# Two graph-attention layers: a reordered stretch between the layers, and signs written two chunks at a time

## What was changed

ScalarE writes the signs of chunks c and c + 1 with one instruction of 128x2048 when c is even, and nothing when c is odd; it waits until both slots are free, and then raises the count by two. In the narrow start, the first two cuts of the steep values stand ahead of the first signs. The last tile's epilogue in layer 0 stands directly behind the last tile, inside the branch. The centring of part 2, the sums of squares of parts 0 and 1 and the squares of the weights move into the loop over the 16 groups of features. The squares of parts 2 and 3 (groups 8 to 15) are no longer made by ScalarE over a whole part and reduced by VectorE, but as in layer 0: a square of the turned features, two products with `pair_mean`, and a small VectorE write for each group. The square root and the inverse of layer 1 are done in two pieces.

```diff
--- before.py
+++ after.py
@@ -67,6 +67,8 @@
 
     NORM_PARTS = [(BLOCKS * a // 8, BLOCKS * b // 8) for a, b in ((0, 2), (2, 4), (4, 7), (7, 8))]
     LAST = len(NORM_PARTS) - 1
+    SUMMED = NORM_PARTS[1][1]
+    EARLY = NORM_PARTS[LAST][0]
     GROUP = 4
     VB = BLOCKS // VALUE_PARTS
     GROUPS = BLOCKS // GROUP
@@ -167,7 +169,6 @@
         norm_ready = sem("norm_ready")
         centred = sem("centred")
         squared = sem("squared")
-        var_ready = sem("var_ready")
         thr_rows_ready = sem("thr_rows_ready")
         steep_scaled = sem("steep_scaled")
         shallow_scaled = sem("shallow_scaled")
@@ -363,7 +364,7 @@
                 src = turn[g % 2][:, 0:2 * P]
                 here = slice(2 * (g % 2), 2 * (g % 2) + 2)
                 ins = nc.scalar.activation(hT[:, here, :].rearrange("p a b -> p (a b)"), src, ACT.Relu)
-                if l == 0:
+                if l == 0 or g * GROUP >= SUMMED:
                     ins = nc.scalar.activation(sqT[:, here, :].rearrange("p a b -> p (a b)"), src, ACT.Square)
                 ins.then_inc(hT_ready, 1)
 
@@ -372,19 +373,17 @@
                 cols, sd, wT, dT = small[l]
 
                 for g in range(2 * l, GROUPS):
-                    if l == 1 and g == 7:
-                        square(LAST)
-                    if l == 1 and g == 11:
-                        act.wait_ge(var_ready, 1)
-                        nc.scalar.activation(cols[:, 1, :], cols[:, 0, :], ACT.Sqrt).then_inc(std_ready, 1)
+                    if l == 1 and g * GROUP == EARLY:
+                        act.wait_ge(feat_read, GROUPS + EARLY // GROUP)
+                        nc.scalar.activation(cols[:, 1, 0:EARLY], cols[:, 0, 0:EARLY], ACT.Sqrt).then_inc(std_ready, 1)
                     features(l, g)
 
                 act.wait_ge(norm_done, l + 1)
                 nc.scalar.activation(one_col[:, 4:5], turn[0][:, 2 * P:2 * P + 1], ACT.Sqrt, scale=F / 2.0
                                      ).then_inc(norm_ready, 1)
-                if l == 0:
-                    act.wait_ge(feat_read, GROUPS)
-                    nc.scalar.activation(cols[:, 1, :], cols[:, 0, :], ACT.Sqrt).then_inc(std_ready, 1)
+                act.wait_ge(feat_read, GROUPS * (l + 1))
+                b0 = EARLY if l == 1 else 0
+                nc.scalar.activation(cols[:, 1, b0:], cols[:, 0, b0:], ACT.Sqrt).then_inc(std_ready, 1)
                 act.wait_ge(exp_args, l + 1)
                 d = sd[:, :, 1]
                 nc.scalar.activation(cols[:, 2, :], d, ACT.Exp, bias=one_col[:, 1:2], scale=1.0)
@@ -392,17 +391,22 @@
                 nc.scalar.activation(scale_a[:], cols[:, 4, :], ACT.Exp)
                 nc.scalar.activation(cols[:, 5, :], cols[:, 5, :], ACT.Exp).then_inc(factors_ready, 1)
                 def signs(k, c):
+                    if c % 2:
+                        return
                     n = l * TILES * CHUNKS + k * CHUNKS + c
                     if not (l == 0 and isinstance(k, int) and n < SIGN_SLOTS):
-                        act.wait_ge(chunk_packed, n - (SIGN_SLOTS - 1))
+                        act.wait_ge(chunk_packed, n + 1 - (SIGN_SLOTS - 1))
                     act.nop(nofuse=True)
-                    nc.scalar.activation(sign[:, c % SIGN_SLOTS, :], thresholds[:, c * CHUNK:(c + 1) * CHUNK],
-                                         ACT.Sign, bias=s_row[:, bass.ds(k, 1)]).then_inc(sign_ready, 1)
-
+                    slot = c % SIGN_SLOTS
+                    nc.scalar.activation(sign[:, slot:slot + 2, :].rearrange("p a b -> p (a b)"),
+                                         thresholds[:, c * CHUNK:(c + 2) * CHUNK],
+                                         ACT.Sign, bias=s_row[:, bass.ds(k, 1)]).then_inc(sign_ready, 2)
 
                 def first_signs(*chunks):
                     for c in chunks:
                         act.wait_ge(thr_loaded[c], 16 * (l + 1))
+                        if c % 2 == 0:
+                            act.wait_ge(thr_loaded[c + 1], 16 * (l + 1))
                         signs(0, c)
 
                 def cut_steep_narrow(v):
@@ -426,18 +430,18 @@
 
                 def start(narrow):
                     act.wait_ge(thr_rows_ready, l + 1)
-                    first_signs(0, 1)
                     if narrow:
                         cut_steep_narrow(0)
                         cut_steep_narrow(1)
-                        first_signs(2)
+                        first_signs(0)
                         cut_steep_narrow(2)
-                        first_signs(3)
+                        first_signs(1)
                         cut_steep_narrow(3)
                     else:
                         for n in range(len(WIDE_CUTS)):
                             cut_steep_wide(n)
-                        first_signs(2, 3)
+                        first_signs(0, 1)
+                    first_signs(2, 3)
                     first_signs(4, 5)
                     read_words(0)
                     first_signs(6, 7)
@@ -526,7 +530,6 @@
                     tiles(False)
                 scaled_sums(TILES - 1, 1, True)
                 if l == 0:
-                    square(2)
                     features(1, 0)
                     features(1, 1)
                 negative_exp(TILES - 1)
@@ -585,7 +588,7 @@
                     for q in range(2):
                         mm = pe.matmul(feat[g % 2][:, q * w:(q + 1) * w], hT[:, 2 * (g % 2) + q, :],
                                        wpair.rearrange("p a b -> p (a b)"), start=True, stop=True)
-                    for q in range(2 if l == 0 else 0):
+                    for q in range(2 if l == 0 or g * GROUP >= SUMMED else 0):
                         mm = pe.matmul(feat[g % 2][:, 2 * (w + q):2 * (w + q) + 2], sqT[:, 2 * (g % 2) + q, :],
                                        pair_mean[:], start=True, stop=True)
                     mm.then_inc(feat_done, 1)
@@ -602,7 +605,7 @@
                 pe.wait_ge(thr_ready, l + 1)
                 pe.transpose(acc[0][0:BLOCKS, 0:P], cols[:, 7, :], identity[:]).then_inc(thr_turned, 1)
 
-                pe.wait_ge(inv_ready, l + 1)
+                pe.wait_ge(inv_ready, 1 + 2 * l)
                 for b in range(BLOCKS):
                     mm = pe.matmul(acc[1][0:1, 0:F], inv_std[:, b:b + 1], xs[:, b, :], start=(b == 0),
                                    stop=(b == BLOCKS - 1))
@@ -715,10 +718,10 @@
                 dve.wait_ge(squared, h + 1)
                 link(nc.vector.tensor_reduce(cols[:, 0, b0:b1], scratch[1][1][:, b0:b1, :], AX.X, ALU.add))
 
-            def invert_std(l):
-                dve.wait_ge(std_ready, l + 1)
-                nc.vector.reciprocal(inv_std[:], small[l][0][:, 1, :]).then_inc(inv_ready, 1)
-                dve.wait_ge(inv_ready, l + 1)
+            def invert_std(l, n, b0, b1):
+                dve.wait_ge(std_ready, n)
+                nc.vector.reciprocal(inv_std[:, b0:b1], small[l][0][:, 1, b0:b1]).then_inc(inv_ready, 1)
+                dve.wait_ge(inv_ready, n)
 
             def copy_turned_weights(l):
                 dve.wait_ge(wt_done, l + 1)
@@ -758,37 +761,42 @@
                     nc.vector.tensor_copy(powers[:], powers_f[:])
                     dve.wait_ge(params_in, 16 * 5)
                     copy_turned_weights(0)
-                square_weights(l)
                 if l == 0:
+                    square_weights(0)
                     pair_weights(0)
-                else:
-                    sum_squares(2)
 
                 for g in range(GROUPS):
-                    if l == 1 and g == 6:
-                        centre(3)
-                    if l == 1 and g == 9:
-                        sum_squares(3)
-                        nc.vector.tensor_scalar(cols[:, 0, :], cols[:, 0, :], 1.0 / F, EPS, ALU.mult, ALU.add
-                                                ).then_inc(var_ready, 1)
-                    if l == 1 and g == 13:
-                        invert_std(1)
+                    if l == 1 and g == 15:
+                        invert_std(1, 2, 0, EARLY)
                     dve.wait_ge(feat_done, GROUPS * l + g + 1)
                     here = slice(GROUP * g, GROUP * (g + 1))
                     src = feat[g % 2][:, 0:GROUP * (F + 2)].rearrange("p (b c) -> p b c", b=GROUP)
                     nc.vector.tensor_copy(xs[:, here, :], src[:, :, 0:F])
                     ins = nc.vector.tensor_copy(sd[:, here, :], src[:, :, F:F + 2])
-                    if l == 0:
+                    if l == 0 or g * GROUP >= SUMMED:
                         ins = nc.vector.tensor_scalar(cols[:, 0, here],
                                                       feat[g % 2][:, GROUP * (F + 2):GROUP * (F + 3)], EPS,
                                                       None, ALU.add)
                     ins.then_inc(feat_read, 1)
+                    if l == 1 and g == 1:
+                        centre(2)
+                    if l == 1 and g == 3:
+                        sum_squares(0)
```

(23 more changed lines are left out.)

## The computation

```python
def layer(x, adj, W, a, slope):           # slope 0.2 in layer 0, 0.01 in layer 1
    h = jnp.maximum(_layernorm(x), 0.0)
    Wh = h @ W
    e = (Wh @ a[:64])[:, None] + (Wh @ a[64:])[None, :]
    e = jax.nn.leaky_relu(e, negative_slope=slope)
    attention = softmax(jnp.where(adj > 0, e, -9e15), axis=1)   # -1e12 in layer 1
    return x + jax.nn.elu(attention @ Wh)
```

## The kernel as it stood

| | |
|---|---|
| median of 3 runs | 1423.67 us (1422.08 to 1426.74) |
| profiled execution's own time, and its span | 1422.18 us, 1420.5 us |
| busy: PE, ACT, DVE, POOL | 1351.3, 1255.7, 1155.0, 527.7 us |
| granted clock of TensorE over the span | 0.97 |
| granted clock, 760 to 800 us and 800 to 840 us | 0.83 and 0.66 |
| sign instruction of 128x1024, 1024 of them | 1143 ns each, 1085.8 us together |
| eight signs in a row, in a tile of layer 1 | 8.42 us |
| start of the steep product of two tiles in layer 1 | 1006.94 and 1016.03 us |

### Profiler output for the unedited kernel

How to read it: one execution, slowest core, us unless ns; L and a number is a source line. 1 busy time by engine, 2 the same in 40 slices (tenths; PEclk the granted TensorE clock), 3 DMA queues, 4 the chain that set the end, 5 groups by cost and what they waited for, 6 DMA issues and landing times.

```text
span 1420.5 us, 79476 instructions
## 1 busy us (share of the span) xinstructions
PE 1351.3 (95%) x29250; PEld 1339.9 (94%) x29250; DVE 1155.0 (81%) x4210; ACT 1255.7 (88%) x1749; POOL 527.7 (37%) x1031
## 2 busy tenths in 40 slices
PE   8599999999999999999996769999999999999998
PEld 7499999999999999999996669999999999999998
DVE  3888988988988889898887687777777777777776
ACT  3688999999999999999993499999999999999994
POOL 2136656655666566566551001111111111111112
PEclk9699999999999999999998779999999999999999
DMA  8679999999999999999993210000000000000000
GB/s 184 181 119 189 199 193 206 203 200 194 205 199 203 200 197 202 199 203 198 197 193 81 93 41 7 6 7 7 7 7 7 7 7 7 7 7 6 7 7 11
DMA packets 116720, 156.21 MB, mean 110 GB/s; under 512 B 47744, under 2 KB 48128, under 8 KB 116672
## 3 DMA queue, kind: packets, MB, share of 16 engines
q0 software_dynamic: 74224, 136.09, 53.2%
q1 hardware_dynamic: 41872, 17.39, 4.8%
q10 hardware_dynamic: 576, 2.10, 0.4%
HBM read 285.48 MB, written 4.26 MB: 204 GB/s over the span
## 4 chain that ended last, share of the span: by engine, by line
PE 91%; DVE 4%; issue 2%; DMA 1%; ACT 1%; SPq 0%; POOL 0%; DVEq 0%; ACTq 0%; POOLq 0%
PE acc_steep L641 35%; PE acc_shallow L641 34%; PE pack L626 20%; PE feat L586 1%; DMA thresholds<-threshold 1%; PE turn L560 1%; DVE work L949 0%; DVE steep_values L859 0%; PE feat L589 0%; DMA a_cols<-in_L_gnn_a 0%; DVE late L707 0%; DVE adj_in L846 0%; DVE packed_adj L846 0%; ACT steep_values L411 0%; DVE late L716 0%
## 5 line engine op out<-in xcount | busy, mean ns | idle before, releaser
L399 ACT ACTIVATE sign<-thresholds,s_row 128x1024 bf16<-128x1024 f32 x1024 | 1085.8, 1143 | 15.0 <-DMA thresholds<-threshold 12.0
L641 PE MATMUL acc_steep<-steep_values,work 128*128 128x130 f16 x8192 | 567.2, 221 | 10.7 <-DVE work L949 8.6
L641 PE MATMUL acc_shallow<-shallow_values,work 128*128 128x130 f16 x8192 | 559.2, 220 | 2.3 <-issue 2.3
L641 PEld LDWEIGHTS acc_steep<-steep_values,work 128*128 128x128 fp8e4 x8192 | 485.9, 98 | 13.0 <-issue 10.2
L641 PEld LDWEIGHTS acc_shallow<-shallow_values,work 128*128 128x128 fp8e4 x8192 | 480.7, 97 | 2.6 <-issue 2.5
L626 PE MATMUL pack<-powers,sign 128*128 128x8 bf16 x8192 | 440.1, 166 | 11.8 <-issue 9.3
L626 PEld LDWEIGHTS pack<-powers,sign 128*128 128x128 bf16 x8192 | 386.6, 96 | 10.6 <-issue 10.6
L295 POOL DMA_DIRECT2D adj_in<-in_adj x512 | 289.2, 567 | 149.7 <-PE pack L626 65.0
L310 POOL TENSOR_SCALAR e_mid<-e_mid 128x64 f32<-128x64 f32 x128 | 75.2, 588 | 619.4 <-DVE e_mid L989 619.3
L626 PE MATMUL pack<-powers,adj_in 128*128 128x8 bf16 x4096 | 265.6, 166 | 10.4 <-issue 8.6
L626 PEld LDWEIGHTS pack<-powers,adj_in 128*128 128x128 bf16 x4096 | 246.3, 96 | 13.8 <-issue 13.6
(11 more groups left out here) (171 smaller groups left out, 714.3 us busy)
## 6 DMA issues: line engine op xcount, KB each, us to landing
adj_in<-in_adj POOLq DMA_DIRECT2D x512, 256.0 KB, 7.5
thresholds<-threshold SPq DMA_DIRECT2D x16, 512.0 KB, 6.9
packed_adj<-in_x_turned ACTq DMA_DIRECT2D x4, 512.0 KB, 5.8
x_in<-in_x SPq DMA_DIRECT2D x64, 32.0 KB, 5.3
x_after_layer<-x_out SPq DMA_DIRECT2D x64, 32.0 KB, 4.1
x_in<-x_after_layer SPq DMA_DIRECT2D x64, 32.0 KB, 1.8
out_x<-x_out SPq DMA_DIRECT2D x64, 32.0 KB, 1.5
adj_in<-x_after_layer POOLq DMA_DIRECT2D x2, 512.0 KB, 7.8
```

The costliest lines, as they stand in the source:

```text
L399: nc.scalar.activation(sign[:, c % SIGN_SLOTS, :], thresholds[:, c * CHUNK:(c + 1) * CHUNK], ACT.Sign, bias=s_row[:, bass.ds(k, 1)]).then_ ...
L641: mm = pe.matmul(acc[w][:, 0:values.shape[2] * C1], work[:, w, b, :], values[:, b, :, :].rearrange("p t c -> p (t c)"), start=(b == 0), st ...
```

## A guess before measuring

The prediction took TensorE as the limit in the steady tiles. Savings of 1.8 us (layer 0 start) and 2.3 us (layer 1 start), all else zero, gave 1423.7 - 4.1 = 1419.5 us, range 1413.5 to 1425.

## Measured

Faster: a run takes 0.73% less time than it did.

| | before | changed |
|---|---|---|
| median | 1425.2 us (4 runs, 1422.08 to 1428.1) | 1412.57 us (4 runs, 1408.77 to 1418.09) |
| ratio to before | | 0.9927, 95% interval 0.9903 to 0.995 |
| second measurement, ten runs | 1422.77 us | 1414.2 us; ratio 0.9948, 0.9927 to 0.997 |
| the profiled execution's own time, its span | 1422.18, 1420.5 us | 1418.09, 1416.4 us |

The changed kernel is faster: by 10.4 us in the first measurement (7.1 to 13.8) and by 7.4 us in the second (4.3 to 10.4). These gains, and those further down, are the ratio on record applied to the time of the kernel before; it is not the quotient of the two medians, which lie 12.6 and 8.6 us apart. The forecast was 4.2 us. The two profiles differ by 4.1 us, but the profiled execution was the slowest of the four of the changed kernel, so its span is no measure of the gain.

The account below looks back on a forecast made before the run.

Parts of the forecast that it names:

- The two starts: Each layer's start: narrow cuts no longer behind signs awaiting the threshold load; 1.8 us saved in layer 0, 2.3 in layer 1.
- one reserve: Layer 1's start: signs of tile 1 then limit TensorE, so only 2.3 of VectorE's 3.59 us wait counted as saved.
- Signs of two chunks in one instruction (pairs): Steady tiles: pairs land 0.2 to 0.5 us ahead of their pack, so no stall and no gain.
- the strongest way to the slow side: Tiles of both layers: pair 0.15 us too late once a tile, about 19 us over 128 tiles, giving 1438 us.
- estimate of 0.05 to 0.1 us saved a pair: ScalarE's signs: two chunks in one instruction save 0.05 to 0.1 us a pair, which TensorE does not need.
- The stretch between the layers: Between layer 0 and layer 1: earlier epilogue and moved work counted as zero, give or take 4 us.
- the 7 us: Between the layers: starting the last epilogue earlier removes some 7 us before the last rows are stored, but isn't kept.

## Looking back

### Why the prediction was right in direction and too small

**The main cause.** The first two cuts of the steep values (ScalarE's part in splitting them into two 16-bit parts) no longer stand behind signs that wait for the thresholds' load. In the kernel before, ScalarE's first sign waited 5.02 us for that load in layer 0 and 6.60 us in layer 1, and VectorE waited for the cut behind it. With that order alone the kernel took 1416.97 us for 1422.77, ratio 0.9953 (0.9933 to 0.9973); with everything of the change but that order it took 1422.55 us for 1422.52, ratio 0.9993 (0.9978 to 1.0008). The whole change gave 0.9927 (0.9903 to 0.995) and, measured again, 0.9948 (0.9927 to 0.997). What follows rests on eight profiles: the kernel before, the changed kernel twice, and one each of the kernels with one part of the change alone or with all but one part.

**The two starts, predicted at 1.8 us (layer 0) and 2.3 us (layer 1): right mechanism, sizes near, one reserve too large.** VectorE's waits for the first cut, 1.84 and 3.59 us, fell to none. In the four profiles with the old order this wait was 1.84 to 3.22 us in layer 0 and 2.01 to 4.19 us in layer 1. From the end of the features to the first steep product, less this wait, they took 30.6 to 31.2 us in layer 0 and 27.7 to 28.1 us in layer 1; the four profiles with the cuts first took 30.9 to 31.1 us and 27.5 to 27.9 us with no wait. So the start became shorter by the wait, long or short. In layer 0, kernels with single signs took 33.1 us with the old order and 31.1 us with the cuts first (means of two profiles each). In layer 1, over all eight profiles, it was 31.4 us with the old order and 27.8 us with the new one (means of four), so 3.6 us. Of the 3.59 us the prediction held 1.3 us back, since signs were to limit TensorE in the first tile. What was given back was 0.6 us: tile 0 of layer 1 took 12.4 us for 11.8 us, again by means of four. Clock and signs share it. The kernel before, TensorE in tile 0 of layer 1 (timeline):

```profile
834.09 1.03 PE L641 MATMUL acc_steep<-steep_values,work 128*128 128x130 f16 x8
834.91 0.40 PE L626 MATMUL pack<-powers,sign 128*128 128x8 bf16 x8
835.17 0.95 PE L641 MATMUL acc_steep<-steep_values,work 128*128 128x130 f16 x8
835.96 0.34 PE L626 MATMUL pack<-powers,sign 128*128 128x8 bf16 x8
836.16 0.63 PE L641 MATMUL acc_steep<-steep_values,work 128*128 128x130 f16 x8
```

The changed kernel, the same place:

```profile
830.32 1.03 PE L644 MATMUL acc_steep<-steep_values,work 128*128 128x130 f16 x8
831.14 0.40 PE L629 MATMUL pack<-powers,sign 128*128 128x8 bf16 x8
831.40 0.94 PE L644 MATMUL acc_steep<-steep_values,work 128*128 128x130 f16 x8
832.18 0.34 PE L629 MATMUL pack<-powers,sign 128*128 128x8 bf16 x8
832.38 0.63 PE L644 MATMUL acc_steep<-steep_values,work 128*128 128x130 f16 x8
```

Eight products with their packs come every 1.08 us at 1.2 GHz (granted clock 0.50 from 832 to 835 us, before) and every 0.67 us at 2.4 GHz (1.00 from 836.2 to 838.8 us). Before, the product began at 831.93 us and had three such groups at the low clock ahead of the one in which it rose; in the changed kernel it began at 827.08 us and had four. One more group at 0.41 us is half of the 0.8 us that tile 0 grew by between these two profiles; another 0.27 us is one late pack (in the changed kernel the group at 833.05 us was followed by the next at 833.99 instead of 833.72). In the second profile of the changed kernel four groups ran at the low clock as well, and three packs came late, by 0.28, 0.09 and 0.60 us. The last of them:

```profile
829.80 0.34 PE L629 MATMUL pack<-powers,sign 128*128 128x8 bf16 x8 [0.44 <-ACT sign L401]
```

Counted like this, late packs cost this product 0.27, 0.97, 0.59 and 0 us in the four profiles with the cuts first, and 0, 0, 0 and 0.71 us with the old order. The number of groups at the low clock scatters too: with the stretch alone it was three and the tile took 11.24 us, with the pairs alone six and it took 12.49 us. So the signs did limit the first tile, as predicted, but by some 0.3 us in the mean and not by 1.3 us; the other 0.3 us lie in the clock and in the shallow product.

**Signs of two chunks in one instruction (pairs), predicted to bring nothing in the steady tiles: held, but a gain elsewhere was missed.** From tile 1 of layer 1 to the last shallow product all eight profiles show 566.30 or 566.31 us, while pairs took ScalarE's busy time from 98.77 to 92.99 us in 100. Layer 0 from tile 1 on took 682.0 us in the mean with pairs and with single signs. So the strongest way to the slow side, a pair that comes 0.15 us late once a tile, did not happen in the steady tiles. The prediction's estimate of 0.05 to 0.1 us saved a pair was low. Back to back, single signs start every 1.04 us (eight in 8.42 us, the last of them 1.14 us long) and pairs every 1.9 us (two in 3.90 us), which is 0.18 us less a pair. What was missed lies in tile 0 of layer 0, where ScalarE's program blocks between the signs of chunks 4 and 5: with pairs it took 15.0 us (mean of four profiles, 14.73 to 15.35), with single signs 16.5 us (mean of four, 15.69 to 17.11). Its steep product took 8.92 to 9.26 us with pairs and 9.71 to 9.91 us with single signs, 0.76 us between the means and no overlap. The rest of the tile took 5.79 to 6.34 us and 5.78 to 7.37 us, so the other 0.7 us of the 1.45 are within the scatter. How much of the 0.76 us the clock brings is not separated. Under the old order of the start this is paid back there, because the cuts stand behind a pair that waits for two chunks of thresholds: VectorE's wait for the first cut grew from 1.84 us to 2.79 us in layer 0 and from 3.59 to 4.19 us in layer 1, and pairs alone came to a ratio of 1.0002 (0.9983 to 1.0021). With the cuts first this cost is gone, since no cut waits for the signs.

**The stretch between the layers, counted as zero, give or take 4 us: held.** The last epilogue did start some 8 us sooner, and the gap without a wait that the profile shows moved behind it, 2.84 us long. From the first turn (TensorE's first transpose behind layer 0) to the end of the features the stage took 30.0 us with the new stretch (mean of five profiles, 28.97 to 31.24) and 31.1 us with the old (mean of three, 29.81 to 32.72): 1.1 us, less than the scatter. With the stretch alone the kernel took 1419.96 us for 1422.77, ratio 0.9989 (0.9964 to 1.0014). The prediction's reasons for losing the 7 us again were the moved gap, more work in the loop over the features and the lower clock. The profiles add where much of it went: VectorE's copy of the 14th group of features came 25.1 us after the first turn (792.99 less 767.91) for 28.9 us before (798.38 less 769.47), so 3.8 us sooner. But from that copy to the end of the features it took 6.16 us for 1.90 us, because ScalarE's square root, with a table load of 1.28 us, now stands ahead of the 15th group: TensorE waited 1.21 us for it and then ran the last two groups at the lower clock. Whether another place for the square root keeps the 3.8 us was not tried.

**The sum.** By means over the profiles of the kernels with the old order and single signs, and of the changed kernel: layer 0's start 2.1 us (33.1 to 31.0) and layer 1's start 2.9 us (30.9 to 27.9), less 1.1 us in its tile 0 (11.3 to 12.4). To this come layer 0's tile 0 with 1.45 us and the stretch with 1.1 us: about 6.5 us. With layer 1's start and tile 0 taken over all eight profiles (3.55 and 0.6 us) it is 7.6 us. The second measurement says 7.4 us (4.3 to 10.4), the first 10.4 us (7.1 to 13.8). The prediction had 4.2 us: 1419.5 us, against a median of 1412.57 us that lies 0.9 us under its range, and 1414.2 us in the second measurement, inside it. The direction and the main cause were right; the size of the gain was not. The step that failed is the pairs' term: they were counted as nothing because the steady tiles don't need them, and tile 0 of layer 0, which was 1.45 us shorter with them (0.76 us of it clear of scatter), was left out. The 1.3 us held back in layer 1 for the signs was the other term off, with 0.6 to 1.1 us in its place. The two starts alone, at 4.1 us in the prediction, come to 3.9 to 5.1 us in the profiles, while the kernel with nothing changed but the order of cuts and signs gained 6.7 us (3.8 to 9.5). The rest of the first measurement's 10.4 us has no place in the profiles; that it is scatter was not shown. Nor is it settled how much the pairs bring: with everything of the change but the pairs the ratio was 0.9966 (0.9946 to 0.9986), which overlaps both measurements of the whole. In the prediction's arithmetic, 4.1 us off 1423.7 is 1419.6 us, and its 1438 us should be 1439; nothing hangs on either.

### What to carry to other kernels

An engine's program is a queue: look for an instruction that waits long (here 5.0 to 7.6 us for a load) and stands ahead of work that others wait for and that is ready. Putting the ready work first is a change of a few lines and gave 6.7 us, more than rewriting the stretch between the layers (1.5 us, zero not excluded) or halving the number of sign instructions (none that could be measured). Relief for an engine brought nothing where another was the limit, even with the first at 98.77% busy (566.31 us with and without it); look instead where that engine blocks in the middle of what it feeds.

When two profiles differ by less than a stage's scatter, compare stage by stage and make more profiles: here the untouched first stage alone varied by 5.4 us, and it hid about half of the gain in the first pair of profiles (4.1 us between their spans).

### What the runs showed of the hardware

- A sign instruction of ScalarE over 2048 elements a partition takes 2000 ns, over 1024 elements 1143 ns: 0.84 ns an element and 0.29 us besides. The Trainium skill, ScalarE: Activation LUTs, section Rules for kernel authors, has about 0.3 us for an activation and about 0.83 ns an element; the trace agrees. Back to back, though, what is saved by merging two is 0.18 us and not 0.29 us: single signs start every 1.04 us, before the 1.14 us of the one ahead are over, and pairs every 1.90 us.
- Near the program's start TensorE's clock fell to 1.2 GHz and came back to 2.4 GHz at different times under the same instructions: mean granted clock from 10 to 24 us of 0.57, 0.58, 0.63, 0.63, 0.76, 0.76, 0.76 and 0.88 in the eight profiles. The first stage took 40.75 and 41.25 us at the lowest two and 35.85 us at the highest. The Trainium skill, TensorE: Matmul & The Clock Gate, section What's actually happening, calls the point at which the clock rises variable from run to run, by about 500 ns either way. The trace agrees that it varies, and shows more: the mean granted clock was 0.82 from 16 to 18 us and 1.00 after it in the kernel before, but 0.50 until 24 us and 0.62 from 24 to 26 us in the kernel with the cuts first alone, so the rise came some 9 us later.
- VectorE stood still for 2.84 to 3.03 us at the end of its branch with no wait that the profile shows, and TensorE, in the kernel before, for 6.20 us (layer 0) and 5.26 us (layer 1) at the start of its own. Moving work from behind the branch into it moved VectorE's gap and did not remove it.
